# Storing the SAGE layer's residual from SyncE's DMA queue instead of ScalarE's

## The chip, the cores and the metric

The kernel runs on one core of one Trainium2 chip. TensorE (PE), VectorE (DVE), ScalarE (ACT), GpSimd (POOL) and SyncE (SP) each take their instructions in their own order and meet at semaphores; DMAs are issued from the queues of SP, ACT and POOL. The metric is device time in microseconds (us) for the whole program. Before the change three runs gave 6034.22 to 6036.94 us, median 6035.35 us.

## The reference

A graph network over 6250 nodes with 128 features and 206,250 edges. First come two SAGE convolutions, a residual and a layer norm, then three relational convolutions (five edge types), a ReLU, a residual and a layer norm. Cut to the part that the change touches:

```
def _sage_conv(x, src, dst, Wl, bl, Wr):
    msg_sum = jax.ops.segment_sum(x[src], dst, num_segments=N_NODES)
    deg = jax.ops.segment_sum(jnp.ones((src.shape[0],), x.dtype), dst, num_segments=N_NODES)
    agg = msg_sum / jnp.maximum(deg, 1.0)[:, None]
    return agg @ Wl.T + bl + x @ Wr.T
...
h = jax.nn.relu(_sage_conv(x, src, dst, W1l, b1l, W1r))
out = _sage_conv(h, src, dst, W2l, b2l, W2r)
...
x = _layernorm(x + out)
```

The term `x + h @ W2r.T + b2l` of the second convolution needs no neighbours. The kernel computes it during the first convolution and calls it the residual.

## The kernel before, in words

The 6250 nodes are padded to 49 tiles of 128, in 17 chunks of three tiles (384 nodes; the last chunk has one tile). A chunk's message sum is a product of all node features with a dense 0/1/2... adjacency block for the 384 targets, 49 tiles deep, with the features split into three bf16 pieces.

The SAGE part is a software pipeline of slots (`SLOTS`, s = 0, 1, ...), each cut into 24 ticks. In slot s, for s under 17:

- one-hot codes of chunk s are made by DVE (`onehots`, L1055 and L1058), a unit of 8 edge pairs a tick, into a buffer for two units. PE multiplies them to adjacency columns (`build`, L852 and L854), ACT casts these from PSUM into the adjacency block of chunk s (`evict`, L971 and L974). There are two blocks, used in turn.
- PE multiplies chunk s-1's finished block with the features (`dense`, L876), six or so products a tick.
- chunk k = s-2 is finished (`finish`). At tick 1 DVE divides the sums by the degrees into `mean` (L1098). At tick 3 PE multiplies by the weights (L902, L903). At tick 7 DVE writes the residual (L1104), at ticks 8 and 10 it makes the pieces of h for the second convolution.

`residual = mean` (L256): both names are the same buffer of 128x384 f32, and there is one of it. So the next chunk's `mean` may be written only when the residual of the chunk before has been stored to `residual_d` in DRAM: `vec.wait_ge(residual_out, 16 * k)` at tick 1.

SP issues most transfers, in program order (`sage_sync`). In each slot it loads the input rows of the next chunk to be finished (L772), stores the degree counts in eight small DMAs as ACT delivers them (L782), then, when the slot's last unit is done, the inverse degrees (L785) and, for chunks 0 to 14, the whole finished adjacency block of 4704 KB (L788), which the second convolution loads again later. Chunks 15 and 16 stay in SBUF.

From slot 17 on no more adjacency is built. PE works through the second convolution, which adds the stored residual back in, and the relational convolutions follow.

Of the kernel before, what the change touches and what calls it, by code (L numbers as in the profile page):

```python
# [5 lines left out]
P = 128  # L6
# [36 lines left out]
CHUNK = CHUNK_TILES * P  # L43
CHUNKS = -(-NODE_TILES // CHUNK_TILES)
# [128 lines left out]
def chunk_tiles(c):  # L173
    return min(CHUNK_TILES, NODE_TILES - c * CHUNK_TILES)


def resnorm_gnn(nc, a, out):
# [19 lines left out]
    residual_d = dram("residual_d", (P, NODES_PADDED))  # L197
# [7 lines left out]
    with ctx:  # L205
# [50 lines left out]
        residual = mean  # L256
# [450 lines left out]
        sage_psum, h_made, back_psum, residual_made, residual_out = sem("sage_psum"), sem("h_made"), sem("back_psum"), sem("residual_made"), sem("residual_out")  # L707
# [44 lines left out]
        def sage_sync(sp):  # L752
# [10 lines left out]
            for s in range(SLOTS):  # L763

                k = s - 1
                if 0 <= k < CHUNKS:
                    c, tiles = TASKS[k][1], chunk_tiles(TASKS[k][1])
# [8 lines left out]
                if s < CHUNKS:  # L776
                    for n in range(groups_of(s)):
                        i = groups_before(s) + n
                        cols = min(COUNT_UNITS, units_of(s) - n * COUNT_UNITS) * UNIT * 2 * RELATIONS
# [9 lines left out]
                if s == 0:  # L789
                    sp.wait_ge(span_kept, 3 * SPANS)  # L790
                    sp.dma_start(lo_d, lo_plain[:, :]).then_inc(dense_codes_out, 16)
                    sp.wait_ge(rel_kept, SPANS - FIRST_DENSE_SPAN)
                    sp.dma_start(rel_d, rel_code[:, :]).then_inc(dense_codes_out, 16)
                if s == CHUNKS:
                    sp.wait_ge(counts_out[0], 16 * -(-(groups_before(CHUNKS - 1) + groups_of(CHUNKS - 1)) // 2))
                    sp.wait_ge(counts_out[1], 16 * ((groups_before(CHUNKS - 1) + groups_of(CHUNKS - 1)) // 2))
                    sp.wait_ge(chunk_summed, CHUNKS)
                    for half, to in enumerate((w1, w1_low)):
                        sp.dma_start(to[:, :, :], a["L1_gnn_W1"][:, half * P:(half + 1) * P, :].rearrange("r p o -> p r o")).then_inc(low_in, 16)
                    for half, to in enumerate((w1_root, w1_root_low)):  # L800
                        sp.dma_start(to[:, :], a["L1_gnn_root1"][half * P:(half + 1) * P, :]).then_inc(low_in, 16)

                k = s - 1
# [147 lines left out]
        def sage_scalar(act, keep_span, keep_rel):  # L951
            def evict(n):

                c, at_batch, i = n // (TICKS * 2), n % (TICKS * 2), n // 2
                act.wait_ge(batch_psum, n + 1)
                if at_batch == 0:
                    if c == 1:
                        act.wait_ge(spilled, 48)
                        act.wait_ge(flags_made, 1)
                    if c >= 2:  # L960
                        act.wait_ge(chunk_summed, c - 1)
                        act.wait_ge(crowd_checked, c - 1)
                        act.wait_ge(adjacency_out[HALF[c]], 16 * (c // 2))
                if n % 2 == 1:
                    u = i - units_before(c)
                    g, m = groups_before(c) + u // COUNT_UNITS, u % COUNT_UNITS
                    if m == 0 and g >= 2:
                        act.wait_ge(degrees_made, g - 1)
                        act.wait_ge(counts_out[g % 2], 16 * (g // 2))
                    width = UNIT * 2 * RELATIONS  # L970
                    act.copy(count_row[:, g % 2, m * width:(m + 1) * width], bank[BUILD_BANKS[n % 4]][:, COUNT_COLS]).then_inc(counts_kept, 1)  # L971
                pairs = bank[BUILD_BANKS[n % 4]][:, 0:BATCH * PAIR_COLS].rearrange("p (m h d) -> p h m d", m=BATCH, d=2)
                to = adjacency[HALF[c]][:, :, at_batch * BATCH * 2:(at_batch + 1) * BATCH * 2].rearrange("p h (m d) -> p h m d", d=2)
                act.copy(to, pairs).then_inc(evicted, 1)  # L974

            def finish(k, tick):
                conv, c = TASKS[k]
                tiles = chunk_tiles(c)
                cols = tiles * P
                even, odd = bank[FIN_BANKS[0]], bank[FIN_BANKS[1]]  # L980
                if conv == 0:
                    if tick == 1:
                        act.wait_ge(x_turned, k + 1)
                        act.wait_ge(residual_made, k)
                        act.copy(x_T[:, 0:cols], even[:, 0:cols]).then_inc(x_kept, 1)
                    if tick == 4:
                        act.wait_ge(sage_psum, k + 1)
                        if k == 0:
                            act.wait_ge(bias_in, 16 * 7)
                        act.wait_ge(back_psum, k)  # L990
                        act.activation(h_T[:, 0:cols], odd[:, 0:cols], ACT.Relu, bias=bias[:, 0:1]).then_inc(h_made, 1)
                    if tick == 7:
                        act.wait_ge(back_psum, k + 1)
                        if k == 0:
                            act.wait_ge(span_kept, 3 * SPANS)
                            act.wait_ge(flags_made, 1)
                        if c == REL_CODE_CHUNK:
                            act.wait_ge(dense_codes_out, 32)
                        act.copy(h_pieces[:, c * CHUNK_TILES:c * CHUNK_TILES + tiles, 0, :], odd[:, 0:cols].rearrange("p (t f) -> p t f", f=P)).then_inc(high_made, 1)
                    if tick == 9:  # L1000
                        act.wait_ge(residual_made, k + 1)
                        act.dma_start(residual_d[:, c * CHUNK:c * CHUNK + cols], residual[:, 0:cols]).then_inc(residual_out, 16)
                        act.wait_ge(rest_made, k + 1)
                        act.copy(h_pieces[:, c * CHUNK_TILES:c * CHUNK_TILES + tiles, 1, :], rest[:, 0:cols].rearrange("p (t f) -> p t f", f=P)).then_inc(middle_made, 1)
                else:
                    seen, n = k - CHUNKS, (k - CHUNKS) % 2
                    rows = typed_rows[:, n, 0:tiles, :]
                    if tick == 9:
                        act.wait_ge(variance, seen + 1)
                        act.activation(rstd[:, 0:tiles], moments[:, 0:tiles, 1], ACT.Sqrt, bias=eps[:, 0:1]).then_inc(deviation, 1)  # L1010
                    if tick == 13:
                        act.wait_ge(normed, seen + 1)
                        if seen >= 2:
                            act.wait_ge(typed_out[n], 16 * (seen // 2))
                        act.copy(rows[:, :, 0:P], normed_rows[:, 0:tiles, :]).then_inc(high_made, 1)
                        act.copy(rows[:, :, ROW:TYPED_ROW], type_hot[:, c * CHUNK_TILES:c * CHUNK_TILES + tiles, :])
                        act.wait_ge(x1_back, seen + 1)
                        act.copy(x1_T[:, c * CHUNK:c * CHUNK + cols], odd[:, 0:cols]).then_inc(x1_kept, 1)
                    if tick == 16:
                        act.wait_ge(rest_made, X1_SPLITS + seen + 1)  # L1020
                        act.copy(rows[:, :, P:2 * P], rest[:, 0:cols].rearrange("p (t f) -> p t f", f=P)).then_inc(middle_made, 1)

            for s in range(SLOTS):
                for u in range(TICKS + 1):
                    if (s, u) in SPANS_AT:
                        keep_span(SPANS_AT[s, u])
                    if (s, u) in RELS_AT:
                        keep_rel(RELS_AT[s, u])
                    if s < CHUNKS and 1 <= u <= units_of(s):
                        i = units_before(s) + u - 1  # L1030
                        for n in (2 * i, 2 * i + 1):
                            evict(n)
                    if 0 <= s - 2 < len(TASKS) and u < TICKS:
                        finish(s - 2, u)
                if s == CHUNKS + 4:
                    act.wait_ge(emb_psum, 1)
                    for n in range(3):
                        cols = slice(n * 512, min((n + 1) * 512, RELATIONS * WIDE))
                        act.copy(emb_1[0:NODE_TYPES, cols], bank[BUILD_BANKS[n]][0:NODE_TYPES, 0:cols.stop - cols.start])
                    act.copy(emb_root[:, :], bank[BUILD_BANKS[3]][0:NODE_TYPES, 0:WIDE]).then_inc(emb_kept, 1)  # L1040
# [1142 lines left out]
```

## Time and profile before

| | us |
|---|---|
| median of three runs | 6035.35 |
| the profiled execution | 6035.35 |
| its span on the core | 6033.5 |
| PE busy | 4630.4 (77%) |
| POOL busy | 3583.5 (59%) |
| DVE busy | 2966.5 (49%) |
| ACT busy | 1296.2 (21%) |

The span is the time from the first to the last instruction in the trace; the 1.85 us between it and the execution's own time lie around it. A share is over the whole span, and the kernel has very different stages: the adjacency is built from about 118 us to 861 us, the second SAGE convolution runs to about 1300 us, and the relational convolutions, with GpSimd's gathers, take the rest. In the rows further down each line gives what the view's own header says; "SPq" and "ACTq" are the instructions that issue DMAs, and their landing time is from the issue to the last byte's signal.

### The profile page before, as it was taken

What the parts mean: (1) busy time and instruction counts of PE and PEld (TensorE: products, weight loads), DVE (VectorE), ACT (ScalarE), POOL (GpSimd) and SP (SyncE); (2) the same over time, 40 slices, a digit from 0 to 9 for tenths busy, and PEclk for the clock granted to TensorE, in tenths of its full rate; (3) what the DMA queues carried; (4) which work ended last, traced back from release to release, by engine and by line L of the source; (5) the groups of instructions that cost most, each with busy time, mean ns of one, the idle gap of its engine ahead of it and who ended that gap; (6) DMA issues with size and microseconds to landing.
All of it is one profiled execution on the core that took longest, in us unless ns stands there. A gap on an engine that the chain in (4) does not pass through costs nothing. (4 is left out here: it accounts for less than half of the span.)

```text
span 6033.5 us, 91554 instructions
## 1 busy us (share of the span) xinstructions
PE 4630.4 (77%) x34588; PEld 2926.8 (49%) x34588; DVE 2966.5 (49%) x7467; ACT 1296.2 (21%) x2385; POOL 3583.5 (59%) x3576
## 2 busy tenths in 40 slices
PE   2798999976666666666665558888888798999888
PEld 1466666643333333333333335555555455555555
DVE  6898861137788888787783221222212212222222
ACT  2566640013334343343341000000000000000000
POOL 5000000027777777777777747777777677777776
PEclk6799999987778878877886669999999899999999
DMA  3223226544444444454453335655656555555554
GB/s 90 111 107 138 107 107 230 218 167 134 130 138 140 131 141 138 129 146 134 122 149 110 114 129 158 198 189 176 195 158 197 184 161 169 165 163 166 169 158 124
DMA packets 428453, 903.90 MB, mean 150 GB/s; under 512 B 71170, under 2 KB 335116, under 8 KB 406124
## 3 DMA queue, kind: packets, MB, share of 16 engines
q0 software_dynamic: 169216, 348.44, 21.1%
q1 hardware_dynamic: 126580, 450.83, 20.6%
q10 hardware_dynamic: 132216, 98.74, 5.2%
q8 instruction: 278, 4.55, 0.3%
q14 instruction: 163, 1.34, 0.1%
HBM read 692.22 MB, written 205.05 MB: 149 GB/s over the span
## 5 line engine op out<-in xcount | busy, mean ns | idle before, releaser
L1402 POOL DMA_INDIRECT messages<-table,src_rows x2552 | 2584.3, 1013 | 853.7 <-issue 752.0
L1453 PE MATMUL couple_bank<-slices,pieces 128*128 128x384 fp8e4 x10290 | 1809.3, 333 | 0.0
L1453 PEld LDWEIGHTS couple_bank<-slices,pieces 128*128 128x128 bf16 x10290 | 1006.3, 100 | 653.1 <-issue 65.7
L1691 DVE TENSOR_TENSOR sums<-sums,bank 128x120 f32 x873 | 236.5, 271 | 1861.6 <-PE bank L1415 1799.4
L1415 PE MATMUL bank<-group_hot,messages 128*128 128x120 bf16 x10476 | 790.8, 233 | 460.4 <-DMA messages<-table,src_rows 302.4
L1402 POOL DMA_INDIRECT messages<-table,rel_rows x940 | 914.4, 973 | 342.4 <-issue 279.7
L1415 PEld LDWEIGHTS bank<-group_hot,messages 128*128 128x128 bf16 x10476 | 697.3, 107 | 677.6 <-issue 582.4
L1679 DVE TENSOR_SCALAR rel_hot<-couple_bank,rel_dense 128x490 bf16<-128x490 f32 x1344 | 952.5, 709 | 0.0
L1561 ACT CAST stage<-couple_bank 128x980 fp8e4<-128x980 f32 x672 | 656.1, 976 | 1110.4 <-PE couple_bank L1431 1109.2
L1431 PE MATMUL couple_bank<-rel_hot,lo_dense_hot 128*128 128x490 bf16 x1344 | 477.8, 444 | 457.5 <-ACT stage L1561 320.2
L1383 POOL IOTA iota_rel_i<- 128x250 int32 (+1 forms) x2 | 1.5, 776 | 1182.6 <-DMA table<-typed_rows 1182.6
L876 PE MATMUL couple_bank<-adjacency,x_pieces 128*128 128x384 bf16 (+1 forms) x2499 | 469.4, 329 | 0.0
L1431 PEld LDWEIGHTS couple_bank<-rel_hot,lo_dense_hot 128*128 128x128 bf16 x1344 | 80.1, 101 | 714.4 <-ACT stage L1561 504.2
L876 PE MATMUL couple_bank<-adjacency,h_pieces 128*128 128x384 bf16 (+1 forms) x2499 | 398.9, 320 | 0.0
L1690 DVE TENSOR_TENSOR type_sums<-type_sums,bank 3x120 f32 x403 | 106.4, 264 | 568.2 <-PE bank L1419 562.9
L1669 DVE TENSOR_TENSOR group_hot<-iota,group_code 128x480 bf16<-128x480 f16 x873 | 344.9, 395 | 1.6
L1678 DVE TENSOR_SCALAR lo_dense_hot<-iota,lo_dense 128x128 bf16<-128x128 f16 x1344 | 339.2, 252 | 0.0
L876 PEld LDWEIGHTS couple_bank<-adjacency,h_pieces 128*128 128x128 bf16 x2499 | 238.4, 98 | 151.8 <-issue 3.8
L876 PEld LDWEIGHTS couple_bank<-adjacency,x_pieces 128*128 128x128 bf16 x2499 | 224.8, 100 | 120.9 <-issue 18.6
L1055 DVE TENSOR_TENSOR lo_hot<-iota,lo_code 128x1024 bf16<-128x1024 f16 x392 | 268.0, 684 | 26.6 <-PE couple_bank L854 14.2
L1500 PE MATMUL bank<-scaled,w 128*128 128x256 f32 (+1 forms) x500 | 212.8, 608 | 86.1 <-DVE type_scaled L1730 86.1
L1638 ACT ACTIVATE rstd<-moments,eps 128x2 f32<-128x2 f32 (+1 forms) x21 | 6.2, 296 | 1223.4 <-DVE moments L1819 1223.4
(269 smaller groups left out, 3696.0 us busy)
## 6 DMA issues: line engine op xcount, KB each, us to landing
slices<-relations_d SPq DMA_DIRECT2D x70, 1200.0 KB, 5.7
slices<-relations_d SPq DMA_DIRECT2D x70, 1152.0 KB, 5.5
adjacency_d<-adjacency SPq DMA_DIRECT2D x15, 4704.0 KB, 14.5
adjacency<-adjacency_d SPq DMA_DIRECT2D x15, 4704.0 KB, 14.9
relations_d<-stage ACTq DMA_DIRECT2D x84, 500.0 KB
messages<-table,src_rows POOLq DMA_INDIRECT x2552
relations_d<-stage ACTq DMA_DIRECT2D x84, 480.0 KB
inverse<-inverse_d SPq DMA_DIRECT2D x52, 640.0 KB, 5.0
```

What stands on the lines that cost most here:

```text
L876: mm = pe.matmul(bank[SUM_BANKS[k % 2]][:, 0:cols], pieces[:, h, piece, :], adjacency[HALF[c]][:, h, 0:cols], start=(m == 0), stop=(m == N ...
L1055: vec.tensor_tensor(hot[:, i % 2, :, 0:cols].rearrange("p u (c t) -> p u c t", t=2), iota[:, 0:cols].rearrange("p (c t) -> p c t", t=2).un ...
L1402: pool.indirect_dma_start(messages[:, i % MESSAGES, t, 0:ROWS[v]], None, GATHERED[v], bass.IndirectOffsetOnAxis(ap=rows[:, e:e + 1], axis= ...
L1415: mm = pe.matmul(to[:, 0:GROUP_COLS], messages[:, i % MESSAGES, t, piece * P:(piece + 1) * P], group_hot[:, i % MESSAGES, t, :], start=(t ...
L1431: mm = pe.matmul(couple_banks[0][:, q, 0:REL_COLS], lo_dense_hot[:, b % 2, m + q, :], rel_hot[:, b % 2, m + q, :], start=True, stop=True)
L1453: mm = pe.matmul(bank[DENSE_BANKS[K % 2]][:, 0:CHUNK], pieces[M % PIECE_RING][:, tile % PIECE_TILES, piece * P:(piece + 1) * P], slice_of_ ...
L1500: pe.matmul(to[half], w1[:, r, f_cols[half]], scaled[:, r, 0:cols], start=(r == 0), stop=False)
L1561: act.copy(to, from_banks, saturate=False).then_inc(rel_evicted, 1)
L1669: vec.tensor_tensor(group_hot[:, i % MESSAGES, :, :].rearrange("p k (c t) -> p k c t", t=2), iota16[:, 0:GROUP_COLS].rearrange("p (c t) -> ...
L1678: vec.tensor_scalar(lo_dense_hot[:, b % 2, m, :], iota16[:, :], lo_dense[:, b * BATCH + m:b * BATCH + m + 1], None, ALU.is_equal)
L1679: op = vec.tensor_scalar(rel_hot[:, b % 2, m, :], iota_rel, rel_dense[:, b * BATCH + m:b * BATCH + m + 1], None, ALU.is_equal)
L1691: vec.tensor_tensor(sums[:, ds(base, GROUP_COLS)], sums[:, ds(base, GROUP_COLS)], from_bank[:, 0:GROUP_COLS], ALU.add).then_inc(sums_added, 1)
```

## The change

The DMA that stores the residual is issued by SP instead of ACT. On ACT it stood at tick 9 of the slot, right behind the tick in which the residual is made. On SP it stands near the end of the slot's list, behind the slot's adjacency store, and still waits for `residual_made`. Its size, source, target and semaphore are the same, and so are the waits of DVE and of the later loads on it.

```
                     sp.dma_start(rel_d, rel_code[:, :]).then_inc(dense_codes_out, 16)
+                if 2 <= s < CHUNKS + 2:
+                    c, cols = s - 2, chunk_tiles(s - 2) * P
+                    sp.wait_ge(residual_made, c + 1)
+                    sp.dma_start(residual_d[:, c * CHUNK:c * CHUNK + cols], residual[:, 0:cols]).then_inc(residual_out, 16)
                 if s == CHUNKS:
...
                     if tick == 9:
-                        act.wait_ge(residual_made, k + 1)
-                        act.dma_start(residual_d[:, c * CHUNK:c * CHUNK + cols], residual[:, 0:cols]).then_inc(residual_out, 16)
                         act.wait_ge(rest_made, k + 1)
```

SP's queue from the end of slot 2 to the end of slot 3, before the change. `adjacency_d`, `counts_d`, `invdeg_d` and `residual_d` are in DRAM; `adjacency_86` and `adjacency_87` are the two blocks in SBUF.

```order
L785 DMA invdeg_d<-inv_deg 1x384 [waits degrees_inverted]
L788 DMA adjacency_d<-adjacency_86 128x18816 [waits evicted]
L772 DMA x_rows<-in_x 128x3x128 [waits x_turned]
L782 DMA counts_d<-count_row 1x240 [waits counts_kept] x8
L785 DMA invdeg_d<-inv_deg 1x384 [waits degrees_inverted]
```

And the same stretch after it; `mean` is the buffer that holds the residual.

```order
L785 DMA invdeg_d<-inv_deg 1x384 [waits degrees_inverted]
L788 DMA adjacency_d<-adjacency_86 128x18816 [waits evicted]
L797 DMA residual_d<-mean 128x384 [waits residual_made]
L772 DMA x_rows<-in_x 128x3x128 [waits x_turned]
L782 DMA counts_d<-count_row 1x240 [waits counts_kept] x8
L785 DMA invdeg_d<-inv_deg 1x384 [waits degrees_inverted]
```

The residual's store now stands directly behind the adjacency store and ahead of the next input rows, in each slot from 2 to 14; slots 15 and 16 have no adjacency store, and slots 17 and 18 have it alone.

ACT's queue around tick 9 of slot 2, before the change:

```order
L974 CAST adjacency_86<-bank 128x50x8 [waits batch_psum]
L971 COPY count_row<-bank 128x80 [waits batch_psum]
L974 CAST adjacency_86<-bank 128x50x8
L1002 DMA residual_d<-mean 128x384 [waits residual_made]
L1004 CAST h_pieces<-rest 128x3x128 [waits rest_made]
L974 CAST adjacency_86<-couple_bank 128x50x8 [waits batch_psum]
```

After it, with the line numbers of the changed kernel:

```order
L978 CAST adjacency_86<-bank 128x50x8 [waits batch_psum]
L975 COPY count_row<-bank 128x80 [waits batch_psum]
L978 CAST adjacency_86<-bank 128x50x8
L1006 CAST h_pieces<-rest 128x3x128 [waits rest_made]
L978 CAST adjacency_86<-couple_bank 128x50x8 [waits batch_psum]
```

Only the DMA is gone there; the casts keep their order. DVE's and PE's lists are the same instructions in the same order.

## Rows read from the trace of the kernel before

**Rows 1.** The page: span, and the chain that ended last, by line.
```profile
span 6033.5 us, 91554 instructions
POOL messages L1402 13%; PE couple_bank L1453 2%; DMA messages<-table,src_rows 1%; PE bank L1415 0%; PE couple_bank L1526 0%; PE bank L1467 0%; DMA messages<-table,rel_rows 0%; DVE sums L1737 0%; DMA table<-h_rows 0%; PE bank L1521 0%; PE couple_bank L1532 0%; DVE out_rows L1828 0%; DVE h_wide L1784 0%; DVE scaled L1727 0%; PE couple_bank L1520 0%
```

**Rows 2.** Waits of all engines, 300 to 1400 us: us in total, times, longest us.
```profile
POOL iota_rel_i L1383 <- DMA table<-typed_rows: 1182.6, 1, 1182.6
```

**Rows 3.** Stage, us; busy PE, PEld, DVE, ACT, POOL (instructions); PEclk, DMA share, GB/s.
```profile
332.00:846.00 514.00, 463.87 (x4511) 317.47 (x4512) 456.47 (x1050) 316.13 (x914) 0.00 (x0) 0.94 0.31 123
846.00:1182.00 336.00, 336.00 (x2286) 212.47 (x2285) 67.38 (x196) 34.87 (x96) 0.00 (x0) 1.00 0.53 202
```

**Rows 4.** The waits of DVE, then of PE, 289 to 846 us.
```profile
DVE inv_deg L1071 <- ACT count_row L971: 34.9, 52, 1.3
DVE lo_hot L1055 <- PE couple_bank L854: 11.5, 13, 1.2
DVE lo_hot L1055 <- PE bank L854: 10.6, 13, 0.8
...
PE bank L852 <- DVE rd_hot L1058: 55.2, 14, 3.9
```

**Rows 5.** SP in order of time (start us, us, engine), around a slot's start.
```profile
587.76 0.21 SPq L785 DMA_DIRECT2D invdeg_d<-inv_deg  x1
588.02 0.34 SPq L788 DMA_DIRECT2D adjacency_d<-adjacency  x1
590.58 0.40 SPq L772 DMA_DIRECT2D x_rows<-in_x  x1
594.47 0.23 SPq L782 DMA_DIRECT2D counts_d<-count_row  x1
```

**Rows 6.** DVE in order of time, at the same slot's start.
```profile
590.04 0.55 DVE L1098 TENSOR_TENSOR mean<-couple_bank,inv_deg 128x384 f32<-128x384 f32 x1
```

**Rows 7.** The tile adjacency_d: landing of all 15 stores, then of the last.
```profile
DMA to landing us min/median/max: 13.0/14.5/14.6
...
DMA to landing us min/median/max: 13.0/13.0/13.0
```

**Rows 8.** DMA packets, 590.6 to 600.2 us, then 600.3 to 603 us.
```profile
DMA packets 96, 3.59 MB, mean 374 GB/s; under 512 B 0, under 2 KB 0, under 8 KB 0
...
DMA packets 422, 0.24 MB, mean 91 GB/s; under 512 B 34, under 2 KB 420, under 8 KB 420
```

**Rows 9.** ACT in order of time, 601 to 602 us.
```profile
601.75 0.23 ACT L971 COPY count_row<-bank 128x80 f32<-128x80 f32 x1 [0.58 <-DMA counts_d<-count_row]
```

**Rows 10.** The tile residual_d: its 17 stores from ACT (duration ns min/median/max).
```profile
L1002 ACTq DMA_DIRECT2D residual_d<-mean x17: 326/326/369, 263.5 to 890.7; - x17
DMA to landing us min/median/max: 1.9/1.9/3.7
```

**Rows 11.** Tiles adjacency_d and second_odd, 896 to 900 us: one load each.
```profile
L760 SPq DMA_DIRECT2D adjacency<-adjacency_d x1: 320/320/320, 896.5 to 896.5; - x1
DMA to landing us min/median/max: 15.1/15.1/15.1
...
L816 SPq DMA_DIRECT2D second_odd<-residual_d x1: 432/432/432, 897.3 to 897.3; - x1
DMA to landing us min/median/max: 15.0/15.0/15.0
```

**Rows 12.** PE's builds in order of time, after two idle stretches.
```profile
204.11 0.85 PE L852 MATMUL bank<-q_hot,lo_hot 128*128 128x100 bf16 x8 [4.91 <-DVE rd_hot L1058]
...
209.39 0.61 PE L852 MATMUL bank<-q_hot,lo_hot 128*128 128x100 bf16 x8
...
588.96 0.85 PE L852 MATMUL bank<-q_hot,lo_hot 128*128 128x100 bf16 x8 [3.95 <-DVE rd_hot L1058]
...
592.07 0.52 PE L852 MATMUL couple_bank<-q_hot,lo_hot 128*128 128x100 bf16 x8
...
593.44 0.52 PE L852 MATMUL bank<-q_hot,lo_hot 128*128 128x100 bf16 x8
```

## The prediction

> **What bounds the kernel now.** I read the chain that ended last first. It lies in GpSimd's gathers and the late products and shows nothing of the SAGE part [rows 1]. So the second view was the waits: GpSimd starts its long stage only when the relational table has been written, at 1182.6 us [rows 2]. Whatever makes the SAGE part longer moves everything behind it by as much. The busy time by stage says what bounds that part: PE is busy all of the time from 846 to 1182 us, while before 846 us no engine is (PE 464, DVE 456 of 514 us) [rows 3]. There the waits show DVE and PE in lockstep: over the 13 slots from 289 to 846 us DVE waits 34.9 + 11.5 + 10.6 = 57.0 us, 4.4 us a slot, and PE waits for DVE's one-hots 55.2 us, 4.2 us a slot [rows 4]. The one-hot buffer between them holds two units, and builds follow one another every 1.4 us (592.07 to 593.44) [rows 12]. So a stop of DVE that is longer than some 3 us stops PE too, and lengthens the slot.
>
> The question is then when the moved store lands, and whether DVE waits for it. The time-ordered issues give a slot's start: SP issues the adjacency store at 588.02 us and the next input rows at 590.58 [rows 5]; DVE, which comes from its one-hots without a pause, writes `mean` at 590.04 [rows 6]. That is 2.02 us behind the adjacency store's issue.
>
> **Part 1: the store leaves ACT.** It is 17 issues of 0.33 us [rows 10], 5.6 us in all. ACT has 316 of 514 us of work in this stage [rows 3] and is not waited for at tick 9, where the issue stood. I take 0; all of it would be -5.6 us.
>
> **Part 2: the store stands behind the adjacency store on SP.** In slot s = 2 to 14 SP issues 4704 KB first and the residual's 192 KB right behind it, at about 588.02 + 0.34 = 588.4 us in the slot shown. The residual was made at tick 7, so SP does not wait for it. DVE's `mean` of the next slot waits for this landing. Before, the store had been issued around tick 9 and landed in 1.9 us on the median [rows 10], more than half a slot before anybody asked.
>
> How long does it now take? Two rows show what comes behind an adjacency transfer on SP's queue. The input rows (384 pieces of 512 B) were issued at 590.58; from 590.6 to 600.2 us the DMA engines moved 96 packets and not one of them was under 8 KB, then in the next 2.7 us 420 small ones [rows 8]. A count store of 0.9 KB, issued at 594.47 [rows 5], landed at 601.75, when ACT's waiting copy starts [rows 9]. So a queue's small transfers move only when the big one has been worked off. The adjacency store itself lands 14.5 us after its issue, at 602.5 us; of the 15 one took 13.0 us and the longest 14.6 [rows 7].
>
> For the residual I bound the landing from both sides. Early end: the count store's 601.75 - 588.02 = 13.7 us after the adjacency store's issue. Late end: the adjacency's 14.6 us plus a full store of its own, 1.9 us, so 16.5 us. Between them, by the nearest row: in the second convolution a residual load of 192 KB issued at 897.3 behind an adjacency load issued at 896.5 landed at 912.3, and the big one at 911.6 [rows 11], so 0.7 us later. I take 14.5 + 0.7 = 15.2 us, which makes DVE's wait 15.2 - 2.02 = 13.2 us a slot (ends 11.7 and 14.5).
>
> It happens at the start of slots 3 to 15, which is 13 times. The last of the 13 adjacency stores is the quick one (13.0 us), so 12 x 13.2 + 11.7 = 170.1 us. Ends: 13 x 11.7 = 152 us and 13 x 14.5 = 188 us.
>
> The Trainium skill, DMA: Bandwidth & Descriptors, section "Issuing engines are not separate DMA queues", says that DMAs from any engine run on the same 16 DMA engines and interleave, so that a second issuing engine saves only issue time. Read by that alone the move would cost next to nothing; the same page's "Queues, rings and completion order" has each queue's descriptors consumed in order, which is what the packets above show. The first reading is rival B.
>
> What is queued behind the waiting `mean` on DVE: the one-hots of unit 2 and all later ones. PE has two built units to use up and then waits for them, ACT waits for PE, SP's count stores wait for ACT. Nothing of DVE's own work can pass. Then the slot goes on as before. DVE's waits of 1.2 and 0.8 us on PE early in the slot [rows 4] come with PE's late restart after its pause of 3.95 us: unit 0's build at 588.96 takes 0.85 us, the low level of the clock (1.2 GHz), against 0.52 us at the high level (2.4 GHz) from 592.07 on [rows 12]. In the changed kernel PE has these behind it when DVE is released, but it has then been idle for some 11 us and restarts low again. Counted from the release, PE starts unit 2's build sooner than now (unit 2's one-hots take DVE 1.9 us from the release, `mean` included; now PE reaches this build at 593.44, 3.4 us behind 590.04), a gain of 1.5 us. Against it a unit at the low level takes (209.39 - 204.11)/2 = 2.6 us instead of 1.4, a loss of 1.2 us for each. One such unit about cancels the gain, if the low level lasts 3.1 us again; if it lasts 5.3 us, as from 204.11 to 209.39 after a pause of 4.91 us [rows 12], there are two. So this term is 0 to +1.3 us a slot, 0 to 17 us. I take the middle, 0.6 us a slot, 8 us.
>
> **Part 3: the other slots.** Slot 15 has no adjacency store. The residual goes out just behind the inverse degrees, at the place of 588.0 in the slot shown [rows 5], and `mean` is due 2.0 us later; a landing in 1.9 to 3.7 us [rows 10] makes this a wait of 0 to 1.7 us, and I take 0.4. In slots 16 and 17 DVE waits for PE's sums anyway: 0. In slot 18 SP's loads for the second convolution wait for the landing of the last residual already. This store took 3.7 us from ACT [rows 10]; on SP it stands behind four weight loads of the same queue. I take 0.6 us more, with ends -0.5 and +2 us.
>
> **The sum.** 170.1 + 8 + 0.4 + 0.6 = 179 us, from 152 - 5.6 - 0.5 = 146 to 188 + 17 + 1.7 + 2 = 209 us. On the profiled execution's 6035.35 us (span 6033.5 and 1.85 us around it; it is also the median of the runs shown) this is 6214 us, with ends of 6181 and 6244 us.
>
> **The rivals.**
> A. The stop is partly repaid. If PE, with 464 of 514 us busy [rows 3], bounds the slot more than DVE, DVE's own waits of 4.4 us a slot could vanish after the stop. Price: 13 x (13.2 - 4.4) = 114 us, 6150 us. For it speaks that DVE does wait each slot; against it that 34.9 of the 57.0 us are waits for ACT's counts, which follow DVE's own one-hots through PE and ACT at whatever time these are made, and that PE waits for DVE as long. 8 in 100.
> B. The queue interleaves its transfers after all. An adjacency packet takes some 1.6 us (14.5 us less 1.9 of landing, with eight of the block's 128 rows for each of the 16 DMA engines), so the residual would land 3 to 5 us after its issue and DVE wait 1.7 to 3.5 us: 13 x 2.6 = 34 us, 6069 us. The input rows that moved no packet in 9.6 us speak against it. 3 in 100.
> C. No slower. The mechanism is that the store lands before `mean` is due and ACT's freed 0.33 us a slot let the evictions run ahead: -5.6 us, 6030 us. It decides at a landing of under 590.04 - 588.4 = 1.6 us; the shortest of 17 was 1.9 us, with an empty queue. It also takes in that SP reaches the store earlier than its place in the list, for which no row speaks. 3 in 100.
> D. The clock does not come back within a few us of each stop. Ten units a slot at 2.6 instead of 1.4 us would be 12 us a slot more, less the 2 that DVE's own pace hides: 13 x 10 = 130 us, 6344 us. PE's clock in this stage is 0.94 on the mean with a 4 us pause a slot [rows 3], and after both pauses it was back in 3 to 5 us [rows 12]. 4 in 100.
>
> **How the numbers follow.** The forecast has 82 in 100. The likeliest time is 6214 us. The range reaches from 6178 to 6243 us, the bounds of the landing and the restart, with 8 in 10. This kernel's measurement can tell 0.2%, 12 us, from no change. All cases but C are slower by more; C holds no change and, hardly, faster. So: faster 0.01, same 0.02, slower 0.97.
>
> **What would show it.** In the changed profile `mean` (L1100 there) waits for the DMA residual_d<-mean, 13 times, 13 us each and some 170 us in all, and the adjacency stores are 56 us apart instead of 43. The landing of residual_d goes from 1.9 to about 15 us. PE's wait for rd_hot grows by about as much as DVE's, and the stretch from the last adjacency store to the end keeps its length. If the landing is 2 to 5 us, B or C holds and part 2 is wrong; if the landing is 15 us but the slot grows by under 9 us, A; if the slot grows by more than the wait by several us, D.

## The result, and the profile after

The changed kernel took 6208.19 us (median of 4 runs, 6200.7 to 6208.98), against 6036.15 us before. The ratio is 1.0274, 95% interval 1.0255 to 1.0294: slower by 2.7%. The quotient of the two medians is 1.0285; one of the four runs before took 6055.77 us, which moves a mean more than a median. The forecast was 6214 us, in a range of 6178 to 6243.

The page of the changed kernel gives the span, and its waits over the 13 slots (289 to 1012 us, us in total, times, longest us) give the cause. They answer to [rows 4].

```profile
span 6204.9 us, 91554 instructions
...
DVE mean L1100 <- DMA residual_d<-mean: 162.2, 13, 13.1
DVE lo_hot L1057 <- PE bank L858: 26.4, 13, 2.7
DVE inv_deg L1073 <- ACT count_row L975: 25.0, 39, 1.3
DVE lo_hot L1057 <- PE couple_bank L858: 7.6, 13, 0.6
...
PE bank L856 <- DVE rd_hot L1060: 185.5, 27, 11.4
```

A wait that did not exist before is now the longest of DVE's: 13 times, 162.2 us. PE's wait for DVE's one-hots rose from 55.2 to 185.5 us, so the buffer of two units covered only a part of it. One slot's start, in order of time, SP first and DVE below it, shows what meets what ([rows 5] and [rows 6] are the same place before):

```profile
566.53 0.21 SPq L785 DMA_DIRECT2D invdeg_d<-inv_deg  x1
566.79 0.34 SPq L788 DMA_DIRECT2D adjacency_d<-adjacency  x1
567.18 0.43 SPq L797 DMA_DIRECT2D residual_d<-mean  x1
569.36 0.38 SPq L772 DMA_DIRECT2D x_rows<-in_x  x1
...
568.67 0.24 DVE L1060 TENSOR_TENSOR rd_hot<-iota_rd,rd_code 128x80 bf16<-128x80 f16 x1
581.92 0.56 DVE L1100 TENSOR_TENSOR mean<-couple_bank,inv_deg 128x384 f32<-128x384 f32 x1 [13.02 <-DMA residual_d<-mean]
```

The residual's store is issued 0.39 us behind the adjacency store and DVE starts again 15.1 us behind it, in place of 2.02. The tile residual_d, from 289 to 956 us, gives the landing of the 13 stores that stand behind an adjacency store. It was 1.9 us on the median in [rows 10]:

```profile
L797 SPq DMA_DIRECT2D residual_d<-mean x13: 346/430/431, 290.8 to 955.7; - x13
  DVE mean L1100: 162.2, 13
DMA to landing us min/median/max: 13.0/14.6/14.7
```

Where the 171.4 us of the span are, by the times of the same issues in both traces: up to the adjacency store at the end of slot 2 (288.78, now 290.41) +1.6; the next 12 slots, up to the last adjacency store (800.81, now 955.27), +152.8, or 12.7 us each; slot 15 (to its inverse-degree store, 843.76, now 1009.68) +11.5; from there to the table that GpSimd waits for +1.0; and the whole rest +4.5, 0.1% of 4851 us. The wait on the table is [rows 2]; after the change it reads

```profile
POOL iota_rel_i L1385 <- DMA table<-typed_rows: 1349.5, 1, 1349.5
```

### The profile page after: what moved, and what is told of

The parts are those of the page before. It is cut to its first block and busy times, and to the rows that moved or that the text cites. A ratio compares the mean times of both kernels' runs of the same rounds, so it can differ in the third digit from the quotient of the medians.

```text
span 6204.9 us, 91554 instructions
## 1 busy us (share of the span) xinstructions
PE 4668.1 (75%) x34588; PEld 2948.8 (48%) x34588; DVE 2967.2 (48%) x7467; ACT 1295.8 (21%) x2385; POOL 3578.5 (58%) x3576
## 5 line engine op out<-in xcount | busy, mean ns | idle before, releaser
L880 PE MATMUL couple_bank<-adjacency,x_pieces 128*128 128x384 bf16 (+1 forms) x2499 | 486.5, 337 | 0.0
L856 PE MATMUL bank<-q_hot,lo_hot 128*128 128x100 bf16 x1568 | 116.7, 223 | 245.9 <-DVE rd_hot L1060 241.0
## 6 DMA issues: line engine op xcount, KB each, us to landing
adjacency_d<-adjacency SPq DMA_DIRECT2D x15, 4704.0 KB, 14.5
```

Source lines behind the costliest of these rows:

```text
L880: mm = pe.matmul(bank[SUM_BANKS[k % 2]][:, 0:cols], pieces[:, h, piece, :], adjacency[HALF[c]][:, h, 0:cols], start=(m == 0), stop=(m == N ...
```

## The experiments

The kernel before was timed again beside them, with a median of 6043.17, 6042.82 and 6053.22 us in the three jobs. So the ratio is what counts, and the time of this table wait (1182.6 us before) is the cleanest measure of the SAGE part in one trace.

### What stands ahead of the store: e1_ahead

```
+                    if s >= 2:
+                        c, cols = s - 2, chunk_tiles(s - 2) * P
+                        sp.wait_ge(residual_made, c + 1)
+                        sp.dma_start(residual_d[:, c * CHUNK:c * CHUNK + cols], residual[:, 0:cols]).then_inc(residual_out, 16)
                     if s < CHUNKS - 2:
                         sp.wait_ge(evicted, (units_before(s) + units_of(s)) * 2)
...
-                if 2 <= s < CHUNKS + 2:
+                if s >= CHUNKS and s < CHUNKS + 2:
```

> The changed kernel with one difference: in slots 2 to 16 SP issues the residual's store ahead of the adjacency store, right behind the inverse degrees, instead of behind it. Theory (the cost is the 4704 KB ahead of it in the same queue): the store is issued some 2.0 us before mean is due and lands in 1.9 to 3 us, so mean waits 0 to 1 us in 13 slots, 6036 to 6049 us. Rival (the cost is that the store is issued late, or from SP at all, whatever stands before it): it stays above 6150 us.

Measured: ratio 0.9999 (0.9990 to 1.0009), median 6040.15 us. SP in order of time, and the landing of that store:

```profile
590.24 0.34 SPq L789 DMA_DIRECT2D residual_d<-mean  x1
590.62 0.43 SPq L792 DMA_DIRECT2D adjacency_d<-adjacency  x1
...
DMA to landing us min/median/max: 1.9/1.9/1.9
```

Two neighbouring lines of SP's list changed places, and the whole loss was gone. Neither SP as the issuer nor the moment at the end of the slot costs anything that 0.1% would show; `mean` had no wait on this store at all. The freed issues of ACT gain nothing that can be seen either: the table came at 1184.8 us, and the 5.6 us that they could be worth at most are 0.1% and lie just inside the interval.

### Is it the wait or the traffic: e3_own_buffer

```
-        residual = mean
+        (residual_own,), _ = lay(X2 + (CHUNKS - 2) * CHUNK_TILES * PIECES * P * 2, ("residual_own", [P, CHUNK], f32))
+        OWN = CHUNKS - 4
+        residual_of = lambda c: residual_own if c < OWN else mean
...
```

DVE's wait for `residual_out` stands at tick 7, ahead of the writing of these residuals, and no longer at tick 1.

> The changed kernel, but the residual of chunks 0 to 12 has a buffer of its own (in the not yet used end of the h pieces), so mean at tick 1 need not wait for the store; the next residual at tick 7 does. Theory (the whole cost is mean's wait on a landing 15 us after the adjacency store's issue): the landing stays at about 15 us, tick 7 comes 11.9 us after mean, the wait is 0 to 1.5 us a slot, 6036 to 6056 us. Rival (part of the cost is what the store does to the queue, to the input rows and count stores behind it, or to the DMA engines): above 6070 us.

Measured: ratio 1.001 (1.000 to 1.002), median 6049.62 us; the table came at 1189.8 us. The tile residual_d from 280 to 840 us, who waited, and the landing of these 13 stores:

```profile
L799 SPq DMA_DIRECT2D residual_d<-residual_own x13: 346/430/431, 289.5 to 808.5; - x13
  DVE residual_own L1111: 11.6, 8
DMA to landing us min/median/max: 13.2/14.6/14.7
```

The stores are as slow as in the changed kernel (14.6 us), and the time is nearly that of before. So the loss is not the traffic: one buffer has two names, and its next writer comes 2 us after the slow store's issue. With 12 us of distance, 11.6 us of wait are left of 162.2, and the table comes 7.2 us later than before, in place of 166.9; beside that the traffic as such shows no cost.

### How the wait depends on the bytes ahead: e4_between_halves

```
+                        halfway = NODE_TILES // 2 * CHUNK
...
+                        sp.dma_start(adjacency_d[s][:, 0:halfway], block_cols[:, 0:halfway]).then_inc(adjacency_out[HALF[s]], 16)
...
+                            sp.dma_start(residual_d[:, c * CHUNK:c * CHUNK + cols], residual[:, 0:cols]).then_inc(residual_out, 16)
+                        sp.dma_start(adjacency_d[s][:, halfway:], block_cols[:, halfway:]).then_inc(adjacency_out[HALF[s]], 16)
```

> The changed kernel with the adjacency store of each slot issued as two DMAs, each half of the columns, and the residual's store between them. Theory (the wait is the time of the bytes ahead in the queue): half the block takes 6.3 us and 1.9 us to land, the residual 0.7 more, 8.9 us; mean waits 6.9 us in 13 slots, 90 us, about 6126 us. Rival (the wait is a fixed delay of being behind any large store, or the landing waits for everything in flight): nearly as slow as the changed kernel, 6190 us or more.

Measured: ratio 1.0123 (1.0103 to 1.0143), median 6116.48 us.

```profile
DVE mean L1107 <- DMA residual_d<-mean: 78.9, 13, 7.4
```

6.1 us a slot, where I had expected 6.9: none with nothing ahead, 6.1 with half the block, 12.5 with the whole. At these three points the wait is about in proportion to the bytes ahead.

### Is it the queue: e2_act_late, e5_small_act_late, e6_small_sp

The prediction had taken the order within SP's queue as the cause. In e2_act_late the store is on ACT's queue at nearly the same moment, 1.9 us behind the adjacency store's issue in place of 0.4:

```
+                        if 3 <= s <= CHUNKS - 2 and u == 1:      # in ACT's list, behind the first unit's evictions
+                            c = s - 3
+                            act.wait_ge(residual_made, c + 1)
+                            act.dma_start(residual_d[:, c * CHUNK:(c + 1) * CHUNK], residual[:, 0:CHUNK]).then_inc(residual_out, 16)
```

> The kernel before, with ACT issuing the residual's store of chunks 0 to 12 not at tick 9 but one slot on, behind the first unit's evictions, some 2 us after SP's adjacency store has been issued; the other queue, the same moment. Theory 1 (the order binds within one queue, and a DMA engine takes turns between queues): the store's packets slip between the big ones and it lands in 3 to 6 us; mean waits about 4 us in 13 slots, about 6090 us. Theory 2 (the 16 DMA engines are taken until the adjacency block is through, whatever the queue): it lands 12 to 13 us after its issue, mean waits as in the changed kernel, about 6205 us.

Measured: ratio 1.0280 (1.0260 to 1.0300), median 6212.92 us: as slow as from SP's queue. The wait, then the DMA packets (q1 is SP's queue, q10 ACT's) in the 3 us stretches from 573 and from 576 us, and from 579 to 580; the store was issued at 568.73 us, the adjacency store at 566.83:

```profile
DVE mean L1103 <- DMA residual_d<-mean: 163.0, 13, 13.1
...
q1 hardware_dynamic: 31, 1.17, 91.1%
q10 hardware_dynamic: 31, 0.05, 4.2%
...
q1 hardware_dynamic: 32, 1.20, 106.8%
q10 hardware_dynamic: 32, 0.05, 4.6%
...
q10 hardware_dynamic: 73, 0.09, 25.5%
```

The time is what theory 2 gave, but the packets are not what it says. The two queues do take turns, one packet each: 31 against 31, then 32 against 32. A packet of q1 is one block row of 37,632 B, one of q10 a residual row of 1536 B. From 568.8 to 573 us no packet of q10 moves; then each residual row waits for a block row, 63 of the 144 packets in 6 us, and 81 move only from 579 us on, when the block is all but through. To test that, e5 and e6 lay the block in DRAM as seven slabs:

```
-    adjacency_d = dram("adjacency_d", (CHUNKS, P, NODE_TILES * CHUNK), bf16)
+    adjacency_d = dram("adjacency_d", (CHUNKS, 7, P, 7 * CHUNK), bf16)
```

> As e2_act_late (ACT issues the residual's store some 2 us behind SP's adjacency store, on its own queue), but the adjacency block lies in DRAM as seven slabs, so that its store is cut into pieces of 5376 B instead of 37632 B; the bytes are the same. Theory (a DMA engine takes turns between queues piece by piece, and in e2_act_late each 1536 B row waited for a 37632 B row): now each of the residual's 8 rows on an engine waits for one piece of 0.23 us, it lands in 4 to 6 us and mean waits 4 to 6 us in 13 slots, 6090 to 6120 us. Rival (the landing comes only when everything in flight has been written, whatever the pieces): about 6210 us as before.

> The changed kernel with the same cut of the adjacency block into pieces of 5376 B. Theory (within SP's own queue the order of issue binds, so the size of the pieces does not matter): mean waits 12 to 13 us in 13 slots, about 6206 us. Rival (small pieces let the store behind pass): near e5_small_act_late.

Measured: e5 1.0180 (1.0161 to 1.0200), 6150.15 us; e6 1.0276 (1.0258 to 1.0295), 6210.74 us. DVE's wait in e5 and in e6, and q10's packets of e5 in the stretches of 2 us from 550, 552 and 554 us (store issued at 547.81):

```profile
DVE mean L1103 <- DMA residual_d<-mean: 102.8, 13, 8.8
...
q10 hardware_dynamic: 2, 0.00, 0.4%
q10 hardware_dynamic: 115, 0.18, 23.6%
q10 hardware_dynamic: 27, 0.02, 3.0%
...
DVE mean L1100 <- DMA residual_d<-mean: 166.7, 13, 13.4
```

With the same bytes in smaller pieces `mean` waits 4.6 us a slot less for the store on the other queue (7.9 instead of 12.5 us), and next to nothing changes for the store in the block's own queue (12.8 us). With small pieces the choice of the queue does count, then: e5 is about 60 us faster than e6. So within a queue the order of issue binds, and between queues the size of the other queue's pieces does. My number for the wait in e5 was too low (4 to 6 us): only 2 packets of q10 move in the first 4.2 us after the issue. What that delay is was not separated; that pieces already taken up by the DMA engines go first would fit, but is only argued.

### Taking the block out of the way: s0_spread_changed

```
+                        if 1 <= s < CHUNKS - 1 and n < 4:        # behind the first four count stores
+                            store_quarter(s - 1, n)
-                        sp.dma_start(adjacency_d[s], adjacency[HALF[s]][...]).then_inc(adjacency_out[HALF[s]], 16)
```

> The changed kernel with the adjacency block of slot s stored in four quarters in slot s+1, each behind one of the first four count stores, instead of whole at the end of slot s. The residual's store from SP then has no adjacency bytes ahead of it. Theory (the change costs only what stands in front of the store): mean waits 0 to 1 us in 13 slots, 6030 to 6050 us. Rival (the store from SP at the end of the slot is late in any case): above 6060 us.

Measured: ratio 1.0001 (0.9992 to 1.0011), median 6050.19 us beside 6053.22. `mean` waited for a residual's landing once:

```profile
DVE mean L1105 <- DMA residual_d<-mean: 0.5, 1, 0.5
```

The change of this study costs nothing in a kernel whose block is stored in quarters inside the next slot.

### A faster kernel: h1, h2, s1, s2, s3

[Rows 4] and [rows 12] show something else: at each slot's end DVE waits up to 1.3 us for the last count, then spends 2.55 us on a reciprocal (L1077) while PE pauses 3.95 us and restarts at its low clock. The h kernels let DVE make one or two units of the next slot's one-hots first:

```
+                    if s + 1 < CHUNKS and u == units_of(s):
+                        for ahead in range(1):                   # h2 and s3: range(2)
+                            onehots(s + 1, ahead)
                     if s < CHUNKS and 1 <= u <= units_of(s):
                         if u % COUNT_UNITS == 0 or u == units_of(s):
                             degrees(s, (u - 1) // COUNT_UNITS)
```

> The kernel before, with DVE making the one-hots of the next slot's unit 0 ahead of the last degree sum and the reciprocal, instead of behind them. Theory (DVE's wait for the last count, 1.25 us a slot, and PE's pause of 3.95 us at the slot's end lengthen the slot): DVE's wait is filled, about 16 slots x 1.25 = 20 us less, 6016 us, and a little more from a shorter pause of PE. Rival (PE's own work sets the slot): no change, 6036 us.

> The same with the one-hots of units 0 and 1 of the next slot made ahead. Theory: PE has two units of work while DVE does the reciprocal and does not pause, its clock stays at the high level, and DVE's waits of 1.2 and 0.8 us on PE early in the slot go too: 16 x (1.25 + 1.5) = 44 us less, about 5992 us. Rival (the second unit's one-hots wait for the last build and put the degrees later, which mean and SP's stores need): no better than h1_hoist_one.

Measured: h1 0.9963 (0.9950 to 0.9976), 6019.42 us, as expected; h2 0.9991 (0.9981 to 1.0000), 6038.69 us, a miss. ACT's waits for a count store from 289 to 840 us, total and times, in h1 and then in h2:

```profile
  ACT count_row L971: 29.3, 11
...
  ACT count_row L971: 45.6, 13
```

The slot's first count stores stand behind the same 4704 KB as the residual's store does in the changed kernel. In the same stretch of the kernel before they had been waited for 6 times, 3.3 us; with the slot's start pulled forward they became a limit. That is what the quarters should cure:

> The kernel before with the same four quarters. Theory: the count stores, which h1_hoist_one and h2_hoist_two showed to be waited for behind the whole block, wait behind a quarter at most; before this is worth 3 us at most, so 6033 to 6040 us. Rival (the quarters meet the rows and counts in the slot and cost more): above 6050 us.

> h1_hoist_one with the four quarters. Theory (in h1_hoist_one ACT waits for a count store behind the adjacency block 11 times, 29 us, which partly reaches DVE and PE): those waits go, 5 to 15 us less than h1_hoist_one, 6005 to 6015 us. Rival (they are off the path): 6019 us as h1_hoist_one.

> h2_hoist_two with the four quarters. Theory (its expected gain was given back at ACT's 46 us of waits for the count store behind the adjacency block): those waits go and it comes to 5995 to 6010 us, as fast as or faster than s2_spread_hoist_one. Rival (the gain is lost in the order of DVE's own work, where degrees and mean come later): stays above 6020 us.

Measured: s1 0.9985 (0.9974 to 0.9995), 6046.01 us; s2 0.9932 (0.9915 to 0.9950), 6007.93 us, as expected; s3 0.9947 (0.9930 to 0.9964), 6018.42 us, between what I and what the rival expected. ACT waits for no count store from 289 to 840 us in s2. The wait for the table in s2 and in s3:

```profile
POOL iota_rel_i L1391 <- DMA table<-typed_rows: 1138.8, 1, 1138.8
...
POOL iota_rel_i L1391 <- DMA table<-typed_rows: 1147.7, 1, 1147.7
```

s2 is faster than both kernels of this study: 0.68% faster than before, 43.8 us sooner at the table. The table had come at 1160.4 us in h1 and at 1178.5 in h2, so the quarters brought it forward by 21.6 and by 30.8 us. The count waits had eaten most of the 44 us that I expected of h2, but the second unit ahead does not pay even without them: h2 was 18.1 us behind h1 at the table, and s3 is still 8.9 us behind s2. DVE's waits for PE early in the slot are longer in s3, and from 488 us on the second build behind PE's pause of 2.4 us is at the low level, as in this slot:

```profile
DVE lo_hot L1060 <- PE bank L859: 23.2, 14, 2.2
...
570.11 0.87 PE L857 MATMUL couple_bank<-q_hot,lo_hot 128*128 128x100 bf16 x8
```

The wait is 13.7 us in s2. From 289 to 840 us 17 builds of s3 took 0.69 us or more, against 11 in s2, and the granted clock was 0.96 on the mean against 0.98. That fits a restart that costs more in s3, but no run separates it from the changed order of DVE's work, the rival's reason. Absolute times are set against the before runs of the same job, which were some 10 us slower in the last one.

## Why the prediction came out

**The chain of reasons held in its main step.** The store lands about 15 us behind the adjacency store's issue, `mean` waits 13 times, the wait stops PE, and the part behind it moves as a whole. e1 and e3 show both halves of that: without the block ahead, or without the shared buffer, the loss is gone.

**The wait.** Forecast 170.1 us (13.2 a slot), measured 162.2 (12.5). The slot shown fits (13.02 us): the store landed 14.6 us from its own issue, or 15.0 from the adjacency's, against the 15.2 taken. What was mis-sized is the number of quick landings. I took [rows 7] to say that only the last of the 13 adjacency stores is quick. In the trace before, the last three were (13.3, 13.6 and 13.0 us); after the change five of the 13 are (12.9 to 13.3 us), and the wait behind these is 11.5 to 11.8 us, against 12.9 to 13.1 in the other eight. Why a block lands in 13 or in 14.5 us is open.

**The restart.** Forecast 8 us; the 13 slots grew by 164.3 us, 2.1 us more than the wait. Two things went into this that the forecast did not have. The first is the length of the low level. [Rows 12] shows a slot with one build at the low level behind the pause, but the next slot of the same trace has two. The first two lines are of the kernel before, the next three are the slot shown above and the last three a later one, both after the change:

```profile
631.08 0.85 PE L852 MATMUL bank<-q_hot,lo_hot 128*128 128x100 bf16 x8 [3.94 <-DVE rd_hot L1058]
...
634.39 0.87 PE L852 MATMUL couple_bank<-q_hot,lo_hot 128*128 128x100 bf16 x8
...
583.76 0.85 PE L856 MATMUL bank<-q_hot,lo_hot 128*128 128x100 bf16 x8 [10.18 <-DVE rd_hot L1060]
...
586.39 0.71 PE L856 MATMUL couple_bank<-q_hot,lo_hot 128*128 128x100 bf16 x8
...
589.32 0.52 PE L856 MATMUL bank<-q_hot,lo_hot 128*128 128x100 bf16 x8
...
806.05 0.85 PE L856 MATMUL bank<-q_hot,lo_hot 128*128 128x100 bf16 x8 [10.35 <-DVE rd_hot L1060]
...
808.67 0.88 PE L856 MATMUL couple_bank<-q_hot,lo_hot 128*128 128x100 bf16 x8
...
813.07 0.53 PE L856 MATMUL bank<-q_hot,lo_hot 128*128 128x100 bf16 x8
```

Before, the second build was low in 7 of the 13 slots, in every other one; behind the long pauses it is low in 10 of 13 and crosses over in three (0.70 to 0.79 us). So part of the slow restart was there already. DVE's waits for PE at the later of the two places rose by 15.8 us (26.4 from 10.6), and at the earlier one they fell by 3.9 (7.6 from 11.5). The second thing is that DVE's waits for ACT's counts fell by 9.9 us, to 39 from 52 times: one of four a slot is gone. The sum is +2.0 us, which is the 2.1. So rival A was wrong as a whole, but the sentence against it, that a stop does not shorten the count waits, was wrong too. PE's own wait for one-hots grew by 130.3 us, less than DVE's 162.2, which "about as much" in the forecast's signs had not allowed for.

**Parts 1 and 3.** ACT's freed issues were taken at 0, and e1 shows no more. Slots 15 to 18 were taken at +1.0 us and the stretch from slot 15's end to the table grew by 1.0 us, but this agreement is luck. Neither of the two terms came: `mean` at 1011.97 us did not wait, as the store ahead of it, issued at 1009.94, had landed in 1.9 us; and the last residual store landed in 3.7 us from SP as it had from ACT. Slot 16 grew by 1.5 us for another reason. After a pause of the same length (3.94 us) its second build had been at the high level before and ran at the low level now, and the stretch behind it gave 0.5 us back:

```profile
848.07 0.52 PE L852 MATMUL couple_bank<-q_hot,lo_hot 128*128 128x100 bf16 x8
...
1014.19 0.88 PE L856 MATMUL couple_bank<-q_hot,lo_hot 128*128 128x100 bf16 x8
```

**The sum.** The wait and the restart together were 13.8 us too high. The +4.5 us behind the table and +1.6 us ahead of slot 3, which had no term, made up for 6.1 of them, so that 171.4 us stand against 179. That the total came nearer than its terms is luck too. And the range as stated, 6178 to 6243 us, is not quite the 6181 to 6244 us that the ends of the sum give; nothing hangs on it here.

**The step that was too narrow** is the reason given for the late landing. "A queue's small transfers move only when the big one has been worked off" holds for the changed kernel (e6 confirms it), but I drew from it that it was SP's queue that cost. From ACT's queue at nearly the same moment it costs the same (e2). Of the two things that the change altered, the queue and the moment relative to the block, the moment alone decides here, with block rows of 37,632 B. The rows could not show that: before the change no residual store of ACT's was issued while a block was on its way.

The Trainium skill, DMA: Bandwidth & Descriptors, section "Issuing engines are not separate DMA queues", which rival B drew on, has DMAs of all issuing engines interleave on the same 16 DMA engines, so that a second issuing engine saves only issue time. The trace of e2 agrees on the interleaving, and its ratio of 1.0280, against 1.0274 from SP, shows no other saving. For e5 the measurement decides otherwise: there the second queue saved some 60 us against e6. What I had made of it, a landing in 3 to 5 us, was wrong: e2 has one block row for each row of the residual, 25 to 1 in size, and a start some 4 us late.

## What to carry to other kernels

Before moving a DMA, look at what is issued just ahead of it and how soon its semaphore is asked for: a 192 KB store cost 2.7% for standing behind 4704 KB with 2 us of slack, and nothing ahead of it. Another queue alone was no way out when both were in flight together (e2), and smaller pieces alone were none either (e6); both at once took off a third of the loss (e5). The order of issue (e1), a block cut in parts that are spread over the slot (s0), or a buffer of its own (e3) took off all or nearly all. And the same look finds gains: the count stores behind the same block were a limit as soon as the slot's start was tightened.

## What the runs showed of the hardware

Two DMA queues took turns one packet each (31 to 31 and 32 to 32 in 3 us) although the packets were 1536 and 37,632 B. A store issued on the second queue while the first was busy moved next to nothing for its first 4 us (2 packets of 144 in e5, none before 573 us in e2). The cause of this delay is open.

After pauses of the same 3.94 us PE came back to its high level behind one build (848.07, 0.52 us) or behind two (634.39 still 0.87, 636.65 at 0.52), in turn from slot to slot in the kernel before.

The kernel before itself was measured at medians of 6036 to 6053 us in different jobs, so that gains of 0.3% were to be seen only in ratios of the same job.
